# Routing weights computed ahead of the softmax group's sum, and their rows spread by DMA straight from SBUF

**Profile.** The page is one execution under the profiler, slowest core; times in us unless marked ns, Lnnn a source line. Parts: engine busy times, 40 slices in busy tenths (PEclk is TensorE's granted clock), DMA queues, the critical chain, the costliest instruction groups (busy, mean ns, idle before and its releaser), DMA issues.

```text
span 607.1 us, 7839 instructions; the slowest of 8 cores (598.5 to 607.1 us)
## 1 busy us (share of the span) xinstructions
PE 430.7 (71%) x2460; PEld 285.3 (47%) x2460; DVE 450.3 (74%) x734; ACT 395.3 (65%) x764; POOL 167.3 (28%) x189
## 2 busy tenths in 40 slices
PE   1258134366423789997586899984689997779996
PEld 1124012133212446674354576752467775557775
DVE  5736997979989488989975989898757855543442
ACT  1058558586653778998465899983586875345663
POOL 1350984954835300314202003322200301000000
PEclk9985555555555779999777899996888999699999
DMA  6510621112100062221000432310024120024210
GB/s 141 118 41 10 191 99 52 56 50 82 61 0 0 9 111 54 53 52 38 2 1 21 98 74 55 51 40 0 1 76 115 53 79 14 2 75 130 76 53 19
DMA packets 24693, 34.22 MB, mean 56 GB/s; under 512 B 5770, under 2 KB 22090, under 8 KB 24522
## 3 DMA queue, kind: packets, MB, share of 16 engines
q1 hardware_dynamic: 23596, 33.46, 21.2%
q10 hardware_dynamic: 1056, 0.26, 0.2%
HBM read 32.42 MB, written 1.28 MB: 56 GB/s over the span
## 4 chain that ended last, share of the span: by engine, by line
DVE 40%; PE 32%; issue 10%; ACT 9%; DMA 6%; POOL 2%; SPq 1%; DVEq 0%; ACTq 0%; POOLq 0%
PE bank L616 15%; PE bank L645 10%; DVE q L1014 4%; DVE pat L1177 4%; DVE ee L1157 3%; DVE rsum L1159 3%; DVE uring L1280 3%; DMA lring<-w_rows 2%; ACT ee L812 2%; DVE rmax L1131 2%; DVE th L1014 2%; DVE xq L1014 1%; DVE qr L1014 1%; DVE pf L1013 1%; PE bank L688 1%
## 5 line engine op out<-in xcount | busy, mean ns | idle before, releaser
L645 PE MATMUL bank<-w,uring 128*128 128x192 f32 x576 | 117.3, 344 | 0.0
L645 PEld LDWEIGHTS bank<-w,uring 128*128 128x128 f32 x576 | 103.9, 203 | 7.7 <-issue 2.3
L928 POOL TENSOR_SCALAR ee<-ee,rs 128x187 f32<-128x187 f32 x96 | 55.5, 597 | 178.4 <-DVE rs L1163 178.3
L616 PE MATMUL bank<-tT,w1h 128*128 128x384 f16 x384 | 99.8, 343 | 3.6 <-ACT ai L826 3.1
L616 PE MATMUL bank<-tT,w1l 128*128 128x384 f16 x384 | 98.8, 340 | 0.0
L1284 DVE SCALAR_TENSOR_TENSOR uring<-lring,uring 128x384 f32<-128x384 f32 x96 | 53.9, 562 | 29.7 <-ACT lring L789 22.0
L787 ACT ACTIVATE lring<-bank,lift 128x384 f32<-128x384 f32 x96 | 55.5, 579 | 28.0 <-PE bank L616 24.4
L616 PE MATMUL bank<-tT,w1hR 128*128 128x384 f16 x192 | 65.7, 342 | 0.0
L709 ACT ACTIVATE uring<-bank 128x384 f32<-128x384 f32 x96 | 46.3, 483 | 28.1 <-PE bank L616 28.1
L789 ACT ACTIVATE lring<-lring,roof 128x384 f32<-128x384 f32 x96 | 59.0, 615 | 3.1
L798 ACT ACTIVATE ai<-ai,nmax 128x187 f16<-128x187 f16 x144 | 51.6, 440 | 7.9 <-DVE nmax L1014 7.9
(11 more groups left out here) (183 smaller groups left out, 801.9 us busy)
## 6 DMA issues: line engine op xcount, KB each, us to landing
lring<-w_rows SPq DMA_DIRECT2D x96, 96.0 KB, 3.2
wring<-w_rows SPq DMA_DIRECT2D x96, 96.0 KB, 3.0
lring<-in_w SPq DMA_DIRECT2D x4, 768.0 KB, 5.4
uring<-in_w SPq DMA_DIRECT2D x4, 768.0 KB, 5.3
w<-in_w SPq DMA_DIRECT2D x1, 2304.0 KB, 10.4
x<-in_x SPq DMA_DIRECT2D x8, 192.0 KB
ee<-in_wqk SPq DMA_DIRECT2D x1, 960.0 KB, 7.5
out<-res SPq DMA_DIRECT2D x8, 96.0 KB
```

What stands on the lines that cost most here:

```text
L616: last = mm(ps[:, 0:COLS], w[:, col:col + 128], T[:, j, :], start=n == 0, stop=n == 4)
L645: last = mm(o, slot_cols(u[t3 % RING][:, :], s), w2[:, t3, :], start=False, stop=t3 == TILES - 1, skip_group_check=True)
L928: last = G.tensor_scalar(ee[:, i, :], ee[:, i, :], rs4[:, i:i + 1], 1.0, ALU.mult, ALU.mult)
```

**Old kernel.**

| what | us |
|---|---|
| measured, median of 3 | 611.51 |
| the profiled execution's own time | 608.89 |
| its span, slowest core (cores 598.5 to 607.1) | 607.1 |
| VectorE busy | 450.3 (74%) |
| TensorE busy | 430.7 (71%) |
| ScalarE busy | 395.3 (65%) |
| GpSimd busy | 167.3 (28%) |
| VectorE's product (L1280) waiting for the DMA into `lring`, 6 times, 8.0 at most | 29.8 |
| VectorE waiting for ScalarE's second lring pass (L789), 23 times | 22.0 |
| VectorE waiting for ScalarE's square (L812), 10 times | 16.5 |
| VectorE, one group's sum: product L1157 and reduction L1159, each | 2.56, 2.49 |
| rows into `lring` or `wring`, from issue to landing, median | 3.2, 3.0 |

**Reference program.**

```python
def _L0_ffn_ref(x, scale, gate_w, gate_b, w1, b1, w2, b2):      # E, K = 16 experts, top 4
    t = x * rsqrt(mean(x * x, -1) + EPS) * scale
    g = t @ gate_w.T + gate_b
    vals, idx = top_k(g, K)
    w = softmax(vals) / K
    full_w = zeros((T, E)).at[arange(T)[:, None], idx].set(w)
    h = _swiglu(einsum('th,ehf->tef', t, w1) + b1)              # all 16 experts, clamped at 7
    y = einsum('tei,eih->teh', h, w2) + b2
    return x + einsum('teh,te->th', y, full_w) * K

h = tok_pool(x)                       # (64, 375, 192) -> (64, 187, 192), softmax over pairs of tokens
h = h + attn(layernorm(h))            # 12 heads of 16, quantised, softmax with powers of two
h = h + ffn(layernorm(h))
```

**Patch.** The Internal DRAM tensor `w_rows`, the DMA that writes the 16 x 384 weights into it and the wait for that write are removed; the spreading DMAs read the row of `wTs` in SBUF. On VectorE `c_top` goes from the end of step 14 to its beginning and `c_weights` from the end of step 15 into step 14, ahead of `softmax_sum`. On ScalarE the tanh goes from the beginning of step 15 into step 14, after the two passes over `lin`.

```diff
@@ SyncE
-            def spread_weights(b):
-                sp.wait_ge(*c_wT.at(b, 1))
-                sp.dma_start(a["w_rows"][b % 2], wTs[b % 2][:]).then_inc(w_spread.sem, 16)
-                sp.wait_ge(w_spread.sem, 16 * (b + 1))
             def load_w(b, f):
                 if f == 0:
-                    spread_weights(b)
+                    sp.wait_ge(*c_wT.at(b, 1))
...
                     sp.dma_start(wb[slot][64 * half:64 * half + 64, :],
-                                 a["w_rows"][b % 2, e:e + 1, :].to_broadcast([64, COLS])
+                                 wTs[b % 2][e:e + 1, :].unsqueeze(1).to_broadcast([1, 64, COLS])
                                  ).then_inc(w_copied[slot].sem, 16)
@@ ScalarE
                 for t in range(STEPS):
-                    if t == 15 and runs(k - 1):
-                        sc.wait_ge(*c_dve.at(k - 1, C_D))
-                        S.activation(gt[:], gd[:], ACT.Tanh, scale=0.5).then_inc(c_tanh.sem, 1)
...
                         S.activation(lin[f % LRING][:], lin[f % LRING][:], ACT.Relu, scale=-1.0, bias=roof[:]
                                      ).then_inc(d_cap.sem, 1)
 
+                    if t == 14 and runs(k - 1):
+                        sc.wait_ge(*c_dve.at(k - 1, C_D))
+                        S.activation(gt[:], gd[:], ACT.Tanh, scale=0.5).then_inc(c_tanh.sem, 1)
+
@@ VectorE
                 for t in range(STEPS):
+                    if t == 14 and runs(k - 1):
+                        c_top(k - 1)
                     d, f = ffn_at(k, t - TILE_LAG)
                     if runs(d):
                         tile(d, f)
...
                     if t == 14 and runs(k - 1):
-                        c_top(k - 1)
+                        c_weights(k - 1)
                     for part, when, at in ((softmax_max, 0, front_at), (softmax_power, 2, back_at),
                                            (softmax_quotient, 4, front_at), (softmax_sum, 6, front_at)):
...
-                        if t == 15:
-                            c_weights(k - 1)
@@ kernel()
-    aps["w_rows"] = nc.dram_tensor("w_rows", (2, EXPERTS, COLS), mybir.dt.float32, kind="Internal").ap()
```

More of the change, by code:

```diff
@@ L233, in build @@
         w_loaded = [Signal(f"w_loaded{i}") for i in range(2)]
-        w_spread = Signal("w_spread")
         w_copied = [Signal(f"w_copied{i}") for i in range(WRING)]
```

**Effect.** The edit cost 49.0% of the run time.

The kernel became much slower: 910.49 us, the median of 4 runs (909.83 to 911.86), against 611.64 us for the kernel before on the same chip (4 runs, 608.72 to 613.11). The ratio is 1.490, 95% interval 1.484 to 1.496. The profiled execution took 909.83 us, its slowest core's span is 908.0 us. All eight cores take nearly the same time, 905.6 to 908.0 us, where before they differed by 9 us.

What follows compares the result with a forecast made beforehand. The prediction took the once-a-block chain from gate to the next block's first product as the bound. Three boundaries gaining 13.5 us and the fourth 1.5 to 2.5, together 15 to 16, gave 597 us, range 589 to 605.

Steps and rivals of the forecast that it cites:

- The chain that bounds the boundary: Once a block: gate, routing weights, transposition, rows through DRAM, next block's first feed-forward product; waits of this kind sum to 29.8 us.
- The new wait that the order brings: Third boundary: tanh must await ScalarE's step 14 cap at 432.52 us, so VectorE idles from about 429 to 432.8.
- VectorE's own order would then set the first product: Third boundary: rows land at about 441.4 us, VectorE is free at about 441.9, first product some 4.5 us earlier.
- the 13.5 of the sum: Gain in us forecast for the three boundaries that have a group's sum, some 4.5 us at each.
- The total of 15 to 16 us: Whole gain: 13.5 us at three boundaries, plus 1.5 us and up to 1 more of queueing at the fourth.
- the rows 4.25 us as before: Third boundary, after transposition and copies end at 437.1 us: the row transfers take 4.25 us, landing at about 441.4.
- The rival: Row transfers: a single-partition source makes them slow, the whole ending near 1250 us; held unlikely, slower by over 1% 0.05.
- The second half: Row transfers: the single-partition source makes their reads queue; no size of its own; slower by over 1% 0.05.
- the first half: Each row transfer stays on one DMA engine: 5.6 us, 96 tiles about 1070 us; slower by over 1% 0.05.
- The slack of 18 us in the ring of six: Feed-forward tiles: the ring of six gives a mildly slower row transfer some 18 us of slack.

**Why the prediction was wrong.**

The main cause of the measured outcome is the place that the rows are read from. Each transfer of 98304 bytes reads one SBUF partition 64 times, and it takes 3.68 us (27 GB/s) where the transfer from the DRAM table was issued every 0.62 us and landed in about 3 us. The 192 of them fill the time from 207.5 us, when the first is issued, to 899.6 us, when the last product that waits for one starts, and the kernel ends at 908. Four source partitions that share a way out to the DMA engines (0 to 3) were as slow, 3.98 us a transfer, and four that don't (0, 4, 8, 12) took 0.96. With the same transfer reading the row from eight partitions, into which it was copied beforehand, the kernel took 598.91 us; with the SBUF source alone, in the old order, 931.64; with the new order alone and the DRAM table kept, 601.44; the kernel before took 614.79 on the chip of the first and the last of these, and 609.56 on that of the other.

Point by point:

- The chain that bounds the boundary (weights, transposition, table, rows, first product; 29.8 us of waits in all) was read rightly, but for the place of the sum in it at the first boundary. With the DRAM table kept and the order alone changed, the first product at the third boundary came 9.2 us after the end of ScalarE's cap in place of 13.9.
- The new wait that the order brings, VectorE idle before the weights, was forecast as about 429 to 432.8 us, 3.8 us. It measured 4.0 us at that boundary. The start of 429 stood on no row: VectorE was done with the work before the sum at 427.55 (the sum begins at 429.74, after 2.19 us of idleness). The rest of the idleness came ahead of the top-k, which in its new place waited 0.94 us for the gate's values.
- That VectorE's own order would then set the first product, 4.5 us earlier at each of three boundaries, held at two of the three. With the order alone changed, the time from one block's first product to the next fell by 3.9 and 5.1 us at the second and the third boundary. At the first one it gained nothing, as there VectorE had waited for the tanh and not for the sum. The order alone was worth 13.4 us between the medians, which is close to the 13.5 of the sum by luck: the two profiled executions differ by 7.6, and where the rest comes from is not shown.
- The total of 15 to 16 us is near what the change gave when its source didn't limit it: 15.9 us (614.79 to 598.91) with the row in eight partitions, and 19.6 in one run with partitions 0, 4, 8, 12 and mixed weights. As the first boundary didn't give its 4.5 us (with the row in eight partitions its first product came 1.7 us earlier), the agreement is in part luck here too.
- The step that failed is the term "the rows 4.25 us as before". It carried the duration of a transfer from DRAM over to one from a single SBUF partition. The pace of a transfer rose from 0.62 us an issue to 3.68 us, and from issue to landing a row transfer took 14.0 to 14.7 us at the median, since several stand in the queue.
- The rival named this place, that "a source that is a single partition keeps each transfer on one DMA engine or makes its reads queue". The second half is what happened. I priced the first half alone (5.6 us a transfer, 1250 us; 1070 us behind the 209 us before the first row are nearer 1280), and dismissed both with a reason that speaks only to the first: that the 64 destination rows are unchanged says how the work is split over engines, not what they read from. The 16 engines were busy for 0.8 of the time, and a packet of that queue took 432 ns in place of 87.
- The slack of 18 us in the ring of six was no protection. A ring hides a late transfer, not a rate: a tile needs two transfers, about 7.4 us, and in the middle blocks a step of the kernel before took 4.7 us, in the last block 2.6 (three tiles' transfers issued from 570.39 us, the next three tiles' from 578.19).

TensorE's granted clock was lower too. In the last block of the kernel before TensorE was busy throughout (50.0 of 50 us) at a granted clock of 0.97 of full speed, near the level of 2.4 GHz; in the changed kernel it was busy 48.0 of 80 us there, at 0.73. Its busy time rose from 430.7 to 511.0 us, but it waited for ScalarE and VectorE, and these for the rows. That the lower clock follows from the waiting, and is no second cause, is how the traces read; no run tests it alone.

The Trainium skill would have priced the term ahead of the run. SBUF - State Buffer, section "Door 1: The DMA port swizzle", gives about 27 GB/s for one port. An estimate for 98304 bytes from this figure of the Trainium skill is 3.6 us, and the trace has 3.68.

**What to carry to other kernels.**

When a DMA's source moves, price its source side too: bytes divided by the rate of what is read from, against the time that one step of the pipeline has. A broadcast out of one SBUF partition, or out of neighbours that share its way out, ran at 24 to 27 GB/s here; spread over four groups of partitions the same bytes ran at 102 GB/s. Eight copies of the row, which ran at 96, cost one slightly wider product, transposition and copy. And when a change has two parts, work out a sum for each, as here one gained 13 us and the other cost 300. A total that comes out right doesn't show that its terms did: compare each boundary.

**What the runs showed of the hardware that was not expected.**

- Sixteen DMA engines that read one SBUF partition move 27 GB/s, and four engines that read partitions 0, 4, 8 and 12 move 102. (The main queue has 12 small packets fewer for each transfer of the four, and 8 fewer with eight rows in the source.) The sixteen are shown as busy for 0.8 of the time, so a busy DMA engine can be one that waits for its reads: 432 ns a packet against 87.
- The limit is shared by partitions 0 to 3, and partitions 0, 32, 64 and 96 together have that of two groups. Which of these four share with which was not tried one by one.
- A full queue blocks SyncE's issues for the length of a transfer, and so the stores of the output, too: the first in the changed kernel took 3.62 us to issue at 409.30 us, where the one at 341.56 us in the kernel before took 0.36 us.
